# One rough pass fewer from a constant guess, differences of successive states, and new queue orders in a gated recurrence with a mixture of experts behind it

**Trace summary.** One profiled execution on the slowest core, in us unless ns is written; L12 is line 12 of the kernel. 1 busy time (PEld: TensorE's weight loads), 2 busy tenths in 40 slices (PEclk: granted clock), 3 DMA queues, 4 the chain that ended last, 5 costly groups with the idle time before them and its releaser, 6 DMA issues.

```text
span 221.6 us, 4672 instructions; the slowest of 8 cores (218.7 to 221.6 us)
## 1 busy us (share of the span) xinstructions
PE 185.3 (84%) x1427; PEld 144.4 (65%) x1427; DVE 179.9 (81%) x343; ACT 163.6 (74%) x303; POOL 11.3 (5%) x27
## 2 busy tenths in 40 slices
PE   0179979997999399968869799899999999994954
PEld 0066746665887277835557687788888888872332
DVE  0268989999668988899988667889999999966493
ACT  2257978887797767896857887699899799965471
POOL 7100000000000000000007040000000000000000
PEclk9999999999999979999996999999999999998578
DMA  4999991000087000000005919555500000000001
GB/s 123 265 302 360 333 294 68 3 1 0 0 251 319 1 4 0 3 0 0 3 1 174 381 27 374 186 191 189 194 0 3 0 0 3 3 3 0 0 0 47
DMA packets 4515, 22.77 MB, mean 103 GB/s; under 512 B 894, under 2 KB 1292, under 8 KB 2316
## 3 DMA queue, kind: packets, MB, share of 16 engines
q1 hardware_dynamic: 4348, 22.47, 29.9%
q10 hardware_dynamic: 144, 0.01, 0.0%
HBM read 22.21 MB, written 0.26 MB: 101 GB/s over the span
## 4 chain that ended last, share of the span: by engine, by line
PE 58%; DVE 15%; issue 11%; ACT 9%; DMA 4%; DVEq 1%; PEld 0%; PEldq 0%; ACTq 0%; SPq 0%
PE bank L349 22%; PE bank L637 14%; PE bank L624 13%; DMA head<-in_first 4%; PE bank L344 3%; ACT room L800 2%; DVE room L1232 2%; PE bank L713 2%; ACT room L925 1%; PE bank L730 1%; PE bank L449 1%; DVE room L1203 1%; DVE pre_room L1245 1%; DVE w_split_sb L1413 1%; DVE room L1477 1%
## 5 line engine op out<-in xcount | busy, mean ns | idle before, releaser
L349 PE MATMUL bank<-parts 128*128 128x256 f16 x216 | 30.6, 299 | 10.2 <-ACT parts L747 8.6
L800 ACT ACTIVATE room<-bank,vb_act 128x256 f32<-128x256 f32 x72 | 29.4, 474 | 11.9 <-PE bank L349 11.4
L637 PE MATMUL bank<-w_split_sb,room 128*128 128x256 f16 x312 | 36.2, 272 | 1.8 <-DVE room L1409 1.1
L624 PE MATMUL bank<-hT_hi,w_split_sb 128*128 128x256 f16 x224 | 34.8, 280 | 0.3 <-ACT room L930 0.3
L637 PEld LDWEIGHTS bank<-w_split_sb,room 128*128 128x128 f16 x312 | 30.3, 98 | 6.0 <-issue 2.5
L349 PEld LDWEIGHTS bank<-parts 128*128 128x128 f16 x216 | 22.8, 109 | 15.0 <-issue 11.0
L925 ACT ACTIVATE room<-bank,b_sb 128x256 f32<-128x256 f32 x56 | 23.2, 465 | 7.7 <-PE bank L624 6.4
L349 PE MATMUL bank<-pre_room,parts 128*128 128x256 f16 x144 | 21.7, 279 | 6.6 <-DVE pre_room L1245 5.5
L624 PEld LDWEIGHTS bank<-hT_hi,w_split_sb 128*128 128x128 f16 x224 | 22.4, 101 | 3.6 <-issue 0.5
L349 PE MATMUL bank<-state,parts 128*128 128x256 f16 x160 | 22.4, 272 | 0.0
L349 PEld LDWEIGHTS bank<-pre_room,parts 128*128 128x128 f16 x144 | 13.6, 99 | 13.0 <-issue 9.9
(11 more groups left out here) (202 smaller groups left out, 293.8 us busy)
## 6 DMA issues: line engine op xcount, KB each, us to landing
main<-in_w SPq DMA_DIRECT2D x10, 1024.0 KB, 11.1
head<-in_w SPq DMA_DIRECT2D x4, 1024.0 KB, 8.2
head<-in_first SPq DMA_DIRECT2D x2, 768.0 KB, 9.9
head<-in_first SPq DMA_DIRECT2D x2, 512.0 KB, 9.1
pre_room<-in_wgT SPq DMA_DIRECT2D x1, 1024.0 KB, 6.8
pre_room<-in_wuT SPq DMA_DIRECT2D x1, 1024.0 KB, 9.7
pre_room<-in_wdT SPq DMA_DIRECT2D x1, 1024.0 KB, 11.5
head<-in_uw SPq DMA_DIRECT2D x1, 768.0 KB, 13.3
```

Source lines behind the costliest of these rows:

```text
L349: last = mm(half_of(bank, m), weights[:, gt, k, m * P:(m + 1) * P], values[:, k], start=(first and k + m == 0), stop=True, skip_group_chec ...
L624: last = mm(p_up[e % 2][half][:, f % 2 * TOK:(f % 2 + 1) * TOK], w1_part(e, part)[:, k, f * P:(f + 1) * P], states[:, k], start=(i + k == ...
L637: last = mm(p_dn(e, t), values[:, e % 2, f, t * P:(t + 1) * P], w2_part(e, part)[:, f], start=(i + f == 0), stop=(i == 2 and f == KF - 1), ...
L800: last = A(values[:, SCANS[f"{p}{b}"] % 4, m], half_of(held(gt, b), m), ACT.Tanh, bias=vb_act[:, gt * KD + m:gt * KD + m + 1], scale=0.5 / ...
```

**Starting point.**

| what | value |
| --- | --- |
| time, median of 3 runs | 223.83 us (222.58 to 224.1) |
| the profiled execution, time | 223.17 us |
| its span on core 4, first to last instruction | 221.6 us |
| spans of the other cores | 218.7 to 221.0 us |
| TensorE busy | 185.3 us (84%) |
| VectorE busy | 179.9 us (81%) |
| ScalarE busy | 163.6 us (74%) |
| mean DMA rate | 103 GB/s |

**Computes.**

```python
def step(h, xs):
    xzt, xrt, xht = xs
    z = jax.nn.sigmoid(xzt + h @ U_z + vz)
    r = jax.nn.sigmoid(xrt + h @ U_r + vr)
    hh = jnp.tanh(xht + r * h @ U + vh)
    h_new = (1.0 - z) * h + z * hh
    return (h_new, h_new)
...
probs = jax.nn.softmax(x @ gate_w.T, axis=-1)
top2_p, top2_i = jax.lax.top_k(probs, 2)
hh = jax.nn.gelu(jnp.einsum('nd,edf->nef', x, w1) + b1, approximate=False)
all_out = jnp.einsum('nef,efd->ned', hh, w2) + b2
```

**Modification.**

1. **A constant guess.** The first load is now C and C_r. `condition` for U and R comes first; then ScalarE computes a guess of the state (`guess`, tanh of `vh`) and of the reset gate (`guess_r`), and TensorE multiplies the guess with U_z and (times `guess_r`) with U in f32 (`guessed`). `cold` on VectorE puts the result in the constants of the cold pass. `ROUGH` is 2, so n ends at 11.
2. **Differences of successive states.** Pass F adds a bf16 copy of U (`u_bf`, made by `wide_u` on ScalarE inside the body) times the state of D minus the state of E. `undo`, `u_neg` and the products of `moved` are gone. The largest changes are now taken by VectorE straight from these differences: `moved_first` and `moved_last`, three reductions of 128x1024.
3. **New orders** of all queues in the body, other places and counts of `unread` products (29 of 512 columns, 11 before), sigmoid in place of tanh for R of pass E (in f16), and the head of the body begins with `R` of block 0.
4. **Exit and experts.** All `next_pass` come first; ScalarE's tables are loaded by hand (`preload_act_table_set`); `down` makes the products of the high parts before it waits for the low ones; in VectorE's queue `hidden_low(0)` and `low(2, 0)` stand ahead of nearly the whole chain that picks the experts; GpSimd's preparation of the mix waits for `gate_made`, and ScalarE takes its squares at expert 4.

```diff
-ROUGH, DELTAS = 3, 2
+ROUGH, DELTAS = 2, 2
...
-            for i in range(4):
+            for i in range(7):
                 sp.dma_start(head[:, CUTS[i][0]:CUTS[i][1]], a[f"first{i}"]).then_inc(ld_p[i], 16)
-            sp.dma_start(uw, a["uw"]).then_inc(s["ld_u"], 16)
...
+                if p == "D":
+                    last = products(held(gt, b), gt, u_hi, d_rh_first[:, b % 2] if gt == U_ else d_first[:, b])
+                else:
+                    pe.wait_ge(s["u_bf_made"], 2 if gt == U_ else 1)
+                    last = products(held(gt, b), gt, u_bf, d_rh_last[:, b % 2] if gt == U_ else d_last[:, b])
+                summed(last, f"{'RZU'[gt]}{p}{b}")
...
+            def guessed(gt):
+
+                pe.wait_ge(ld_p[u_in[gt]], 16)
+                if gt == Z_:
+                    pe.wait_ge(s["guess_made"], 1)
+                    pe.wait_ge(s["vb_made"], 3)
+                else:
+                    pe.wait_ge(s["guess_rh_made"], 1)
+                for m in range(KD):
+                    for k in range(KD):
+                        last = mm(p_guess[gt][:, m:m + 1], uw[:, gt, k, m * P:(m + 1) * P], (guess if gt == Z_ else guess_rh)[:, k:k + 1],
+                                  start=(k == 0), stop=(k == KD - 1), skip_group_check=True)
+                last.then_inc(s["guess_summed"], 1)
+
+            condition(U_)
+            condition(R_)
...
                     products(sums(gt, n), gt, wx_hi, x_hi[:, n], first=True).then_inc(s[name], 1)
-                    if n == 0:
-                        condition(gt)
+                    if n == 0 and gt == Z_:
+                        condition(Z_)
+                    if n == 0 and gt == U_:
+                        guessed(Z_)
+                        guessed(U_)
...
-                undo(R_, 0)
                 add("F", R_, 0)
-                undo(U_, 0)
                 add("D", U_, 1)
-                undo(R_, 1)
-                undo(Z_, 0)
                 add("F", Z_, 0)
...
                 for t in range(NT):
-                    for i, (values, part) in enumerate(((hid_hi, 0), (hid_hi, 1), (hid_lo, 0))):
+                    for part in range(2):
                         for f in range(KF):
-                            last = mm(p_dn(e, t), values[:, e % 2, f, t * P:(t + 1) * P], w2_part(e, part)[:, f],
-                                      start=(i + f == 0), stop=(i == 2 and f == KF - 1), skip_group_check=True)
+                            mm(p_dn(e, t), hid_hi[:, e % 2, f, t * P:(t + 1) * P], w2_part(e, part)[:, f],
+                               start=(t + part + f == 0), stop=False, skip_group_check=True)
+                pe.wait_ge(s["hid_made"], e + 1)
...
-            act.wait_ge(s["edges_made"], 1)
-            A(warm[:, 1:2], warm[:, 0:1], ACT.Sigmoid)
...
+            nc.scalar.preload_act_table_set("sigmoid_and_others")
+
+            act.wait_ge(s["vb_chain"], 1)
+            A(guess[:], vb[:, U_ * KD:(U_ + 1) * KD], ACT.Tanh).then_inc(s["guess_made"], 1)
+            act.wait_ge(s["vb_chain"], 2)
+            A(guess_r[:], vb[:, R_ * KD:(R_ + 1) * KD], ACT.Sigmoid).then_inc(s["guess_made"], 1)
...
-                A(warm[:, 2:3], warm[:, 0:1], ACT.Tanh)
+                early_split(1)
                 early_split(0)
...
-            A(warm[:, 4:5], warm[:, 0:1], ACT.Exp)
-            act.wait_ge(s["ld_small"], 16 * 7)
+            nc.scalar.preload_act_table_set("exp_and_others")
             act.wait_ge(s["ex_asked"], 1)
             A(ex[:], dl[:], ACT.Exp).then_inc(s["ex_made"], 1)
-            A(warm[:, 1:2], warm[:, 0:1], ACT.Gelu)
+            nc.scalar.preload_act_table_set("gelu_and_others")
+            act.wait_ge(s["ld_small"], 16 * 7)
...
             def moved_first():
 
-                dve.wait_ge(s["d_h_s"], CHANGES["D3"])
-                V.tensor_reduce(moved_3[:], d_h[:, 0, NBL - 1, :, 0:BL // 4], XY, ALU.max, apply_absolute_value=True).then_inc(s["worst_s"], 1)
+                dve.wait_ge(s["d_h_s"], max(CHANGES["D0"], CHANGES["D1"]))
+                V.tensor_reduce(moved_3[:], d_first[:, 0:2].rearrange("p b k t -> p (b k t)"), X, ALU.max,
+                                apply_absolute_value=True).then_inc(s["moved_s"], 1)
...
-            low_after(3)
+            low_after(3).then_inc(s["late_low"], 1)
+            hidden_low(0)
             dve.wait_ge(s["ex_made"], 1)
...
             chained(V.tensor_reduce(st[:, 3], pr[:], X, ALU.max))
+            low(2, 0)
             chained(V.tensor_tensor(eq[:], pr[:], row(3), ALU.is_equal))
...
-            hidden_low(0)
...
-            low(2, 0)
```

504 lines of the change are left out of this document (261 added, 243 removed).

**Outcome.** Run time went down by 1.5%.

The changed kernel takes 220.22 us (median of 4 runs, 219.23 to 221.39), the kernel before 223.35 beside it: ratio 0.985, 95% interval 0.982 to 0.988. The forecast was 218.9, range 214.4 to 222.0. The profiled execution took 219.23; its slowest core is core 2.

A forecast was written before the change was run, and what follows sets the result against it. No engine fills the whole body; VectorE does in its last third, and elsewhere TensorE and VectorE wait for each other. 223.17 - 8.3 (pass) + 3.7 (start) - 2.7 (body) + 3.0 (experts) = 218.9 us, range 214.4 to 222.0.

The forecast's parts named there:

- One pass less: Rough passes: ROUGH from 3 to 2 removes four steps of 2.08 us that nothing else covers, -8.3 us.
- The start: Before the rough passes: the constant guess delays ScalarE's copy of block 0's R product, +3.7 us, bounds 2.5 to 5.
- The body: Loop body up to the start of the last scan: four edits together -2.7 us, bounds ±1.5.
- The head: Start of the body: fewer products ahead of the first R sum, first pass-D product 1.0 us earlier.
- `undo` and the reductions: Body: 48 TensorE products gone, -2.2 us; largest changes as three reductions, last third -1.9, middle +2.4.
- Exit and experts: Behind the body: VectorE's chain behind gelu delays `hidden_low(1)` and with it `down(2)`, +3.0 us.
- The exit: Early `next_pass` lets TensorE leave sooner, but gelu waits for ScalarE anyway: worth 0.
- The split of `down`: First experts: splitting `down(1)` hides 1.75 us of its own wait, but nothing on the line to `down(2)`.
- Behind down(2): From 139.62 to 195.6 TensorE's queue has no idle time, so a shift there reaches the end unchanged; last block untouched.
- The clock rival: Thinner products give two more slow TensorE stretches, one in the body, one behind the exit: 220.8 us, chance 0.18.
- the closed body: Rival: VectorE waits less in the body, which gives -6.5, and the start costs 3: 214.4 us, chance 0.22.
- the stall: Rival: VectorE's new strict order makes each block's F step 1.5 us late, body +3.3: 224.9 us, chance 0.09.

The follow-up runs named there:

- e4: Changed kernel with ScalarE's copies of W_r and the second x block moved ahead of block 0's first gate: 219.88 us.
- e10: Changed kernel with those copies and the third C row earlier, one wait moved, and a third VectorE order behind the exit: 215.62 us.
- e9: Changed kernel with copies of W_r and second x block and third C row earlier, and rough R's wait for Z and U moved: 217.44 us, ratio 0.976.
- e11: e10 plus 8 unread products in TensorE's wait ahead of the first U product of the rough passes: 214.07 us.
- e12: e11 plus 9 and 10 unread products in TensorE's two longest waits of the last block: 212.93 us, ratio 0.957.
- e13: Changed kernel with only the two groups of unread products in the last block, on another chip: 220.78 us, ratio 0.976.

**Why the prediction was right, and where its steps missed.**

- **One pass less, -8.3.** -8.1 in the profile, 8.3 when the pass is put back. Four steps by the period of the earlier trace rows was the whole reckoning.
- **The start, +3.7.** Measured +5.2 on the slowest core, just over the upper bound, +4.6 in the mean. On the slowest core it is the term that was sized worst. The walk itself held: from C's arrival at 7.2 to ScalarE's R input at 21.9 are 14.7 us, and 14.73 is what every core shows; R's product was put 13.65 behind C's arrival and came 13.62 behind the first C row (21.87 less 8.25). The term failed at its first and last link. I took C's arrival from one core of one execution ("C and C_r are there at 7.2"). On core 2 the large load took 6.8 us from issue to landing for 6.0 there, which is 0.8, and `small`, which the C row also needs and the walk left out, landed 0.2 behind it: the C row starts at 8.25, +1.05. And from R's input to the first inject it is 8.98 for 8.56 before: +0.4. The price that I put on the guess, 1.7 to 2.0 a group, is shown by leaving it out (3.6). The Trainium skill (SBUF — State Buffer, section "The DMA setup-cost knee") says that a transfer has a fixed cost of about 2 us that doesn't depend on its size. The traces differ: this small one, issued at 1.06, took 3.7 to 7.0 us on the eight cores, beside a busy queue of large loads, and the measurement decides.
- **The body, -2.7.** -2.5 between cores without a slow stretch (56.89 to 54.35), -3.5 between the slowest ones, since core 4 had a stretch of 0.96 in it and the one of core 2, from 104.8, comes too late to delay the last scan. The head is in the rows: 11.74 for 12.61, -0.9 for the -1.0 forecast. `undo` and the reductions weren't tested alone and stand as argued (the three reductions do run where the walk put them, at 78.8, 80.0 and 100.1); that VectorE's work stays and its waits shrink is shown by the sum of the windows.
- **Exit and experts, +3.0.** Right in mechanism, shown by the two moved lines, too large by 0.8 to 1.0. The walk from `hidden_low(0)` to `hidden_low(1)` gave 8.55 and 8.42 is measured. I had set two terms to nothing. The exit was one ("Worth 0"): `hidden_low(0)` comes 10.21 us behind the scan for 10.70, 0.5 gained ahead of gelu; which of the exit's edits gave it wasn't tried. The split of `down` was the other: 9.9 us from `hidden_low(1)` to `down(2)` for 10.3, and 0.35 of it goes when the split is undone.
- **Behind down(2), 0.** "A shift at 139.62 is a shift at the end" missed by 1.1 us in the mean of the cores, 0.3 on the slowest. 0.27 of it came with the squares and GpSimd's start, which the change list names and the sum left out; the rest is clock, mostly of the last block: 22.60 us on half of the cores before and 23.54 at most, 22.68 to 24.26 after, 22.05 on all in the run with TensorE's waits in it filled. I wrote "the last block isn't touched". Its code isn't; but in the changed kernel, as in half of the experiments, the slow level covered more of it than before.
- **Rivals.** The clock rival had the right mechanism in part: cores 4 and 5 have a stretch in the body and one behind the exit, as it said, but at 216.7 and 217.3 they aren't the slowest. Neither the closed body nor the stall came, and the body ran once, as its rows show.

On the slowest cores the start came out 1.5 later than forecast, the experts' loss 0.8 smaller and the body's gain 0.8 larger, and this nearly cancelled: the span fell by 3.9 for the 4.3 forecast, and the median came 1.3 above the forecast. That the total is closer than its terms is luck. The terms of the pass, the guess and the order behind the exit are borne out by the runs; the misses lie in arrival times, in the clock, and in three small terms that were set to nothing or left out (the exit, the split, the squares). The body's gain is measured as a whole, and of its four edits only the head shows by itself.

**What to carry to other kernels.**

An operation that waits at the head of a strict queue costs what stands behind it: put small independent links into the wait, and only those that must follow behind it. When a start is walked, take for each instruction the last of all its inputs, and an arrival as a range over the cores and not as one number. When one run is to tell whether a small cost is gone, compare cores whose clock is full over the stretch: by the mean of the cores, the 0.27 us of the squares would have been missed. And when TensorE is given its work earlier, look at how long it then waits: in one run a gain of 1.9 us arrived as 0.3, in another, with a wait as long, 2.9 arrived as 2.0 to 2.8. Products that nobody reads, put into the wait, took away the slow stretches behind it.

**What the hardware showed that I had not expected.**

- The slow level of TensorE's clock is an event of its own with a place: it began behind waits of TensorE (1.46 to 3.15 us in the rows above), and cost 1.5 us in the rough passes (20.95 to 22.49), 1.6 in the body (54.35 to 55.98) and up to 2.2 in the last block (22.05 to 24.26). Not every such wait brought it (in the rough passes three cores of eight in e4 and e10, one of eight in e9, whose start is that of e10). Filling the wait took it away on all cores in the rough passes of e11 and e12 and in the last block of e12, and on four of eight in the last block of e13. The Trainium skill (TensorE: Matmul & The Clock Gate, section "HAM oscillation — how this bites in real kernels") describes waits between bursts that put the array back to half its clock each time. The traces agree as far as the level goes, 0.50 behind such waits, but not each time; its example waits for transfers, these for VectorE.
- Slow products don't always cost time: at 0.50 for 17 to 20 us in the last third of the body, the body grew by 1.05 on the cores with no other slow stretch in it.
- A 512 KB transfer and one of 5.5 KB, issued together at 1.06 from two queues, landed within 0.2 to 0.4 us of each other on every core, and their reader began anywhere between 4.98 and 8.25 on the eight cores of one execution: a spread of 3.3 us, larger than most terms of the sum.
